# Loading the second sample of each tile from SyncE's queue instead of GpSimd's

## The chip, the cores and the metric

The kernel runs on one core of a Trainium2 chip. The metric is the device time of one execution in microseconds (us), the median of the runs shown. The core has five engines that run on their own and meet through semaphores: TensorE (PE), VectorE (DVE), ScalarE (ACT), GpSimd (POOL) and SyncE (SP). SP, ACT and POOL each issue DMAs from an instruction stream that is worked off in order; "SPq" in a row is SP's stream.

## The reference, cut to what matters

```
# x (128, 64, 1024), ids (128,) with values 0..15, w (16, 1024, 1024), all float32
y = einsum('bsi,boi->bso', x, w[ids])            # each sample with its own expert
h = einsum('bsd,nrd->nbsr', y, lora_A)           # 8 adapters of rank 16
lora_out = einsum('nbsr,nor->bso', h, lora_B * (2 * lora_weights)[:, None, None])
out = x + (y @ W.T + bias + lora_out)
```

## The kernel before, in words

**Two products.** The first product multiplies each sample by its expert's matrix and stores the result, y, to a scratch tensor in HBM. The second multiplies every y by one matrix `weff`, which the kernel folds at the start from W and the adapters: `lora_sb` is stored to `weff` by ACT, and POOL adds W to it with eight DMAs that accumulate (line 290).

**Slots and tiles.** The samples are sorted by expert, and two samples of the same expert share a slot of 128 rows (2 x 64 tokens). There are 72 slots. The experts that occur are numbered by rank; with the inputs used, ranks 0 to 15 take 5, 5, 4, 4, 5, 4, 4, 3, 3, 6, 4, 6, 3, 3, 3 and 5 slots. That makes 67 slots in use, 0 to 66; slots 67 to 71 are empty, but their x tiles are loaded and prepared like the others and PE runs two short matmuls for each. Then come 64 tiles of the second product; the text numbers them on from the slots, so that tile 72 is the first of them ("the first y tile"). `weff` is treated as rank 16.

**A tile.** The x of one slot is a tile: half h = 0 holds its first sample, h = 1 the second. Each half comes in four DMAs (`load_sample`, line 163, one DMA per block of 32 partitions). Two raw buffers, `x_raw`, take turns, so the load of tile n waits until tile n - 2 has been transposed (`x_turned`). DVE transposes a tile into `x_turn` (line 517, four instructions), ACT rounds it to `x_hi` (line 325, two), and DVE takes the difference `x_lo` (line 524, two). Then it is ready for PE. `x_hi` and `x_lo` have four buffers. DVE waits for both halves before the first transpose.

**An expert.** A matrix comes in four loads of 1 MB (load 0 to load 3), each of four 256 KB DMAs, issued by SP (`load_expert`, line 175). Two raw buffers take turns, so load 0 of a rank can go out when DVE has transposed six of the eight chunks of the rank before, load 1 when it has transposed all eight, load 2 when it has transposed chunks 0 and 1 of this rank, load 3 after chunks 2 and 3. DVE transposes a chunk (line 427), ACT rounds it to `w_hi` (line 317), DVE takes the difference `w_lo` (line 497). The matrices have two buffers, so rank r + 1 is prepared while PE uses rank r.

**The order of the work.** Each engine has a loop over the slots, written out by hand. DVE in slot s does `prepare_x(s + 3)` and then, if slot s is the first of a rank r > 0 ("opens"), `prepare_w` of rank r + 1. ACT in slot s rounds tile s + 3, rounds the matrix if the slot opens, and then moves slot s's result out of PSUM and stores it (`move_y`, line 338; this is ACTIVATE line 342 and two DMAs, line 345). SP goes through the slots with `load_next_expert` (line 217): it reads `slot_opens` from a table in memory, and if the slot opens it reads the rank and the expert's number and issues `load_expert`, with its waits. POOL goes through the tiles with `load_x` (line 277): for each half it reads the sample's number (`entry`, line 160), waits for the raw buffer and issues four DMAs. When SP has been through the slots it loads the y tiles from the scratch tensor (`load_y`, line 189).

**PE.** A slot in use is 48 matmuls, hi by hi, lo by hi and hi by lo for 8 blocks and two halves of the output columns (`products`, lines 619 to 621). The first half waits for the matrix's first four chunks, the second half for all eight. Before them PE waits for the tile (`x_ready`) and for the slot four before to have been moved out.

Of the kernel before, what the change touches and what calls it, by code (L numbers as in the profile page):

```python
# [23 lines left out]
def grouped_adaln_ffn_kernel(nc, x, ids, w, lora_a, lora_b, base_w, bias, lora_weights, out):  # L24
# [4 lines left out]
    SAMPLES, TOK, D = x.shape  # L29
# [14 lines left out]
    RING = 4  # L44
# [5 lines left out]
    with ctx:  # L50
# [123 lines left out]
        def _(sp):  # L174
# [11 lines left out]
            def one(tensor, i):  # L186
                return tensor[bass.ds(i, 1)].rearrange("a s n -> (a s) n")

            def load_y(t, group, u):

                b = (SLOTS + u) % 2
                pos = [entry(sp, order_pos, 2 * t + h, POS - 1) for h in range(2)]


                last = [u + EXPERTS // 2 - (p if isinstance(group, int) else 0) for p in range(2)]
                stores = [sp.snap(group * (32 * RING // 2) + 16 + 32 * (last[p] // 2 + 1))
                          for p in range(2)]
                turned = sp.snap(2 * (t + SLOTS) - 2)
                for p in range(2):
                    sp.wait_ge(stored[p], stores[p])  # L200

                sp.wait_ge(x_turned, turned)
                for h in range(2):
                    sp.dma_start(x_raw[b][:, 2 * h:2 * h + 2, :].rearrange("p m n -> p (m n)"),
                                 y_scr[bass.ds(pos[h], 1)].rearrange("a q (j m) n -> (a q j) (m n)", m=2)
                                 ).then_inc(y_loaded[b], 16)
# [28 lines left out]

            sp.dma_start(ids_i[:, :], ids.rearrange("(s a) -> s a", a=1)).then_inc(ids_loaded, 16)
            load_expert(0, w[0], range(0, LOADS // 2))
            load_expert(0, w[0], range(LOADS // 2, LOADS))
            sp.wait_ge(tables, 1)
            load_rank(1)  # L240
            with sp.Fori(0, SLOTS - AHEAD) as slot:
                load_next_expert(slot)
            for u in range(AHEAD):
                load_y(u, 0, u)
                load_next_expert(SLOTS - AHEAD + u)
# [26 lines left out]
        @block.gpsimd  # L272
        def _(pool):
            nc.gpsimd.iota(iota_i[:, :], [[1, POS]], base=0, channel_multiplier=0).then_inc(iotas, 1)
            nc.gpsimd.iota(chan_i[:, :], [[0, 1]], base=0, channel_multiplier=1).then_inc(iotas, 1)

            def load_x(n, b):
                for h in range(2):
                    sample = entry(pool, slot_sample, 2 * n + h, SAMPLES - 1)
                    load_sample(pool, n, b, h, sample)  # L280

            pool.wait_ge(tables, 1)
            for n in range(AHEAD):
                load_x(n, n % 2)
            for p in range(2):

                pool.wait_ge(stored[p], 16)
            for f in range(FOLDS):
                rows = slice(f * P, (f + 1) * P)
                pool.dma_start(weff[rows, :], base_w[rows, :], accum_op=ALU.add,  # L290
                               max_dma_last_dim=4 * D).then_inc(weff_ready, 16)
            load_x(AHEAD, AHEAD % 2)
            with pool.Fori(RING // 2, SLOTS // 2) as g:
                for b in range(2):
                    load_x(2 * g + b, b)
            pool.wait_ge(bias_loaded, 16)
            with pool.Fori(0, TILES // 2) as g:
                for b in range(2):

                    pool.wait_ge(rest_loaded[b], g * 32 + 32)  # L300
                    nc.gpsimd.tensor_tensor(stage[b][:, :], stage[b][:, :],  # L301
                                            bias_sb, ALU.add).then_inc(rest_biased, 1)
# [376 lines left out]
```

## Time and profile before

| what | value |
|---|---|
| time, median of 3 runs | 1586.28 us (1584.52 to 1587.72) |
| the profiled execution: its own time | 1586.28 us |
| the profiled execution: span from first to last instruction | 1584.6 us |
| PE busy | 1501.5 us (95%) |
| DVE, ACT, POOL busy | 779.5, 385.8, 468.4 us |
| mean granted TensorE clock | 0.981 |
| DMA | 257.74 MB, mean 163 GB/s |

Busy times are sums over the span. PE is busy nearly throughout, so what counts are the stretches in which it is not, and which engine ends each of them. A mean granted clock of 0.981 means that PE ran at its lower level for short stretches only.

### The profile page before, as it was taken

How to read it: one execution, taken by the hardware profiler on the slowest of the kernel's cores; microseconds unless marked ns; L12 is line 12 of the kernel's file. 1: busy time of each engine (PE TensorE's matmuls, PEld its weight loads, DVE VectorE, ACT ScalarE, POOL GpSimd, SP SyncE). 2: the span in 40 equal slices, each digit the busy share in tenths (PEclk: the TensorE clock that was granted, in tenths of full speed). 3: DMA queues.
4: the chain of work that ended last, by engine and by line, in shares of the span. 5: the costliest groups of instructions: out<-in, count | busy, mean ns of one | idle time of the engine just before them, and what ended most of it. 6: DMA issues, size and time to landing. Idle time of an engine off the chain costs nothing.

```text
span 1584.6 us, 28098 instructions
## 1 busy us (share of the span) xinstructions
PE 1501.5 (95%) x6356; PEld 1199.5 (76%) x6357; DVE 779.5 (49%) x1202; ACT 385.8 (24%) x492; POOL 468.4 (30%) x655
## 2 busy tenths in 40 slices
PE   3939999999999999999995999999999999999998
PEld 1628888888888888888874888888888888888886
DVE  3745576646677666466674333333333333333331
ACT  1423343333333433333343111010101010110100
POOL 2325433344233334523332312222221212121211
PEclk9969999999999999999997999999999999999999
DMA  8996688767888877778866655555555555555553
GB/s 133 247 216 165 170 192 176 173 174 180 192 188 193 191 170 182 184 163 198 182 142 200 173 139 143 142 136 146 132 146 137 141 141 141 141 141 139 144 132 79
DMA packets 181733, 257.74 MB, mean 163 GB/s; under 512 B 30928, under 2 KB 137424, under 8 KB 181712
## 3 DMA queue, kind: packets, MB, share of 16 engines
q1 hardware_dynamic: 102944, 138.97, 38.0%
q10 hardware_dynamic: 59184, 76.57, 19.4%
q0 software_dynamic: 19584, 41.98, 9.7%
q14 instruction: 15, 0.12, 0.0%
q8 instruction: 6, 0.10, 0.0%
HBM read 181.93 MB, written 79.69 MB: 165 GB/s over the span
## 4 chain that ended last, share of the span: by engine, by line
PE 81%; DMA 5%; DVE 4%; issue 3%; ACT 2%; ACTq 2%; SPq 1%; DVEq 1%; POOL 0%; POOLq 0%
PE ps L619 27%; PE ps L620 27%; PE ps L621 27%; DMA w_raw<-in_L_cond_weight_dram 3%; DVE w_turn L427 1%; DVE w_lo L497 1%; DMA x_raw<-in_x_dram 1%; ACTq L307 1%; ACT w_hi L317 1%; DMA weff<-lora_sb 1%; DVE x_turn L517 1%; SPq L183 1%; DMA w_raw<-weff 1%; ACT lora_sb L358 0%; DMA coef<-_L_ffn_lora_weights_dram 0%
## 5 line engine op out<-in xcount | busy, mean ns | idle before, releaser
L619 PE MATMUL ps<-w_hi,x_hi 128*128 x2096 | 832.9, 397 | 34.8 <-ACT stage L342 29.8
L620 PE MATMUL ps<-w_lo,x_hi 128*128 x2096 | 831.8, 397 | 0.0
L621 PE MATMUL ps<-w_hi,x_lo 128*128 x2096 | 831.6, 397 | 0.0
L619 PEld LDWEIGHTS ps<-w_hi,x_hi 128*128 128x128 f32 x2096 | 395.7, 189 | 132.8 <-issue 37.1
L620 PEld LDWEIGHTS ps<-w_lo,x_hi 128*128 128x128 f32 x2096 | 395.7, 189 | 95.8 <-issue 0.2
L621 PEld LDWEIGHTS ps<-w_hi,x_lo 128*128 128x128 f32 x2096 | 395.5, 189 | 95.8
L170 POOL DMA_DIRECT2D x_raw<-in_x_dram x576 | 309.6, 561 | 517.0 <-DVE x_turn L517 362.3
L325 ACT ACTIVATE x_hi<-x_turn 128x512 fp32r<-128x512 f32 x272 | 160.0, 626 | 769.4 <-DVE x_turn L517 467.7
L301 POOL TENSOR_TENSOR stage<-stage,w_raw 128x1024 f32<-128x1024 f32 x64 | 154.0, 2406 | 566.5 <-DMA stage<-in_x_dram 566.5
L517 DVE STREAM_TRANSPOSE x_turn<-x_raw 128x256 f32<-128x256 f32 x544 | 193.8, 415 | 163.5 <-DMA x_raw<-in_x_dram 114.6
L524 DVE TENSOR_TENSOR x_lo<-x_turn,x_hi 128x512 fp32r<-128x512 f32 x272 | 177.4, 689 | 172.5 <-ACT x_hi L325 171.2
L566 DVE TENSOR_TENSOR stage<-ps,stage 128x1024 f32<-128x1024 f32 x64 | 78.4, 1225 | 336.4 <-PE ps L621 329.5
L427 DVE STREAM_TRANSPOSE w_turn<-w_raw 128x1024 f32<-128x1024 f32 x136 | 167.2, 1240 | 93.7 <-DMA w_raw<-in_L_cond_weight_dram 62.6
L317 ACT ACTIVATE w_hi<-w_turn 128x1024 f32 (+1 forms) x136 | 144.3, 1061 | 262.2 <-DVE w_turn L427 262.0
L497 DVE TENSOR_TENSOR w_lo<-w_turn,w_hi 128x1024 f32 (+1 forms) x136 | 162.4, 1194 | 27.7 <-ACT w_hi L317 27.4
L342 ACT ACTIVATE stage<-ps 128x1024 f32<-128x1024 f32 x72 | 73.5, 1021 | 87.1 <-PE ps L621 53.4
L637 PE MATMUL ps<-x_hi 128*128 128x512 f32 x10 | 4.3, 532 | 14.3 <-DVE x_lo L524 14.3
L606 PE MATMUL ps<-a_sb,bt_sb 128*128 128x512 f32 x32 | 15.9, 662 | 1.3 <-ACT bt_sb L354 1.3
L595 PE MATMUL ps<-ident,b_sb 128*128 128x128 f32 x8 | 2.0, 428 | 14.3 <-DMA coef<-_L_ffn_lora_weights_dram 14.3
L606 PEld LDWEIGHTS ps<-a_sb,bt_sb 128*128 128x128 f32 x32 | 6.8, 216 | 10.0 <-issue 8.1
L637 PEld LDWEIGHTS ps<-x_hi 128*128 128x128 f32 x10 | 2.1, 237 | 16.1 <-issue 15.9
L595 PEld LDWEIGHTS ps<-ident,b_sb 128*128 128x128 f32 x8 | 1.6, 224 | 14.5 <-DMA coef<-_L_ffn_lora_weights_dram 14.5
(73 smaller groups left out, 36.0 us busy)
## 6 DMA issues: line engine op xcount, KB each, us to landing
w_raw<-in_L_cond_weight_dram SPq DMA_DIRECT2D x256, 256.0 KB, 5.8
x_raw<-in_x_dram POOLq DMA_DIRECT2D x576, 64.0 KB, 3.0
y_scr<-stage ACTq DMA_DIRECT2D x144, 256.0 KB, 4.0
x_raw<-y_scr SPq DMA_DIRECT2D x128, 256.0 KB, 2.7
stage<-in_x_dram SPq DMA_DIRECT2D x128, 256.0 KB, 3.7
out_dram<-stage ACTq DMA_DIRECT2D x128, 256.0 KB, 2.9
weff<-lora_sb ACTq DMA_DIRECT2D x2, 2048.0 KB, 12.6
weff<-in_L_ffn_W_dram POOLq DMA_DIRECT2D x8, 512.0 KB, 14.7
```

Source lines behind the costliest of these rows:

```text
L170: eng.dma_start(x_raw[b][BLK * q:BLK * (q + 1), 2 * h:2 * h + 2, :], rows[:, :, q * SEG:(q + 1) * SEG]).then_inc(x_loaded[h][b], 16)
L301: nc.gpsimd.tensor_tensor(stage[b][:, :], stage[b][:, :], bias_sb, ALU.add).then_inc(rest_biased, 1)
L317: nc.scalar.activation(dst, w_turn[c % TURN][:, :, :], COPY).then_inc(w_rounded, 1)
L325: nc.scalar.activation(x_hi[b][:, h * KT // 2:(h + 1) * KT // 2, :], x_turn[h][:, :, :], COPY).then_inc(x_rounded, 1)
L427: nc.vector.transpose(w_turn[c % TURN][:, :, :].rearrange("p t (m j) -> p m t j", j=BLK), w_raw[load % 2][:, part * P // BLK:(part + 1) * ...
L497: tt(lo, w_turn[c % TURN][:, :, :], hi, ALU.subtract).then_inc(w_ready, 1)
L517: last = nc.vector.transpose(x_turn[h][:, :, s * TOK:(s + 1) * TOK].rearrange("p t (j m) -> p m t j", m=2), x_raw[raw][:, 2 * s:2 * s + 2, ...
L524: tt(x_lo[b][:, ts, :], x_turn[h][:, :, :], x_hi[b][:, ts, :], ALU.subtract).then_inc(x_ready, 1)
L566: tt(stage[u % 2][:, :], ps[u][:, :], stage[u % 2][:, :], ALU.add).then_inc(out_added, 1)
L619: mm(ps[b][:, cols], x_hi[b][:, t, :], hi, start=t == 0, stop=False)
L620: mm(ps[b][:, cols], x_hi[b][:, t, :], lo, start=False, stop=False)
L621: last = mm(ps[b][:, cols], x_lo[b][:, t, :], hi, start=False, stop=t == KT - 1)
```

## The change

POOL now loads only the first half (h = 0) of each tile, four DMAs instead of eight. The second half is issued by SP from the same stream that loads the experts. In SP's loop the second half of tile s + 4 stands ahead of `load_next_expert(s)`; the first four tiles stand in between the parts of the prologue. The waits are the same ones as before: each half of tile n waits until tile n - 2 has been transposed. No buffer, no size and no other engine's order is changed.

```diff
@@ -186,6 +186,11 @@
             def one(tensor, i):
                 return tensor[bass.ds(i, 1)].rearrange("a s n -> (a s) n")
 
+            def load_second_x(n, b):
+
+                sample = entry(sp, slot_sample, 2 * n + 1, SAMPLES - 1)
+                load_sample(sp, n, b, 1, sample)
+
             def load_y(t, group, u):
 
                 b = (SLOTS + u) % 2
@@ -235,11 +240,18 @@
 
             sp.dma_start(ids_i[:, :], ids.rearrange("(s a) -> s a", a=1)).then_inc(ids_loaded, 16)
             load_expert(0, w[0], range(0, LOADS // 2))
+            sp.wait_ge(tables, 1)
+            for n in range(2):
+                load_second_x(n, n)
             load_expert(0, w[0], range(LOADS // 2, LOADS))
-            sp.wait_ge(tables, 1)
+            load_second_x(2, 0)
             load_rank(1)
-            with sp.Fori(0, SLOTS - AHEAD) as slot:
-                load_next_expert(slot)
+            load_second_x(3, 1)
+            with sp.Fori(0, (SLOTS - RING) // 2) as g:
+                for b in range(2):
+                    load_second_x(2 * g + (RING + b), b)
+                    load_next_expert(2 * g + b)
+            load_next_expert(SLOTS - RING)
             for u in range(AHEAD):
                 load_y(u, 0, u)
                 load_next_expert(SLOTS - AHEAD + u)
@@ -274,14 +286,13 @@
             nc.gpsimd.iota(iota_i[:, :], [[1, POS]], base=0, channel_multiplier=0).then_inc(iotas, 1)
             nc.gpsimd.iota(chan_i[:, :], [[0, 1]], base=0, channel_multiplier=1).then_inc(iotas, 1)
 
-            def load_x(n, b):
-                for h in range(2):
-                    sample = entry(pool, slot_sample, 2 * n + h, SAMPLES - 1)
-                    load_sample(pool, n, b, h, sample)
+            def load_first_x(n, b):
+                sample = entry(pool, slot_sample, 2 * n, SAMPLES - 1)
+                load_sample(pool, n, b, 0, sample)
 
             pool.wait_ge(tables, 1)
             for n in range(AHEAD):
-                load_x(n, n % 2)
+                load_first_x(n, n % 2)
             for p in range(2):
 
                 pool.wait_ge(stored[p], 16)
@@ -289,10 +300,10 @@
                 rows = slice(f * P, (f + 1) * P)
                 pool.dma_start(weff[rows, :], base_w[rows, :], accum_op=ALU.add,
                                max_dma_last_dim=4 * D).then_inc(weff_ready, 16)
-            load_x(AHEAD, AHEAD % 2)
+            load_first_x(AHEAD, AHEAD % 2)
             with pool.Fori(RING // 2, SLOTS // 2) as g:
                 for b in range(2):
-                    load_x(2 * g + b, b)
+                    load_first_x(2 * g + b, b)
```

## Rows read from the trace of the kernel before

**Rows 1.** The page's first part: busy time, share of the span, instructions.
```profile
PE 1501.5 (95%) x6356; PEld 1199.5 (76%) x6357; DVE 779.5 (49%) x1202; ACT 385.8 (24%) x492; POOL 468.4 (30%) x655
```

**Rows 2.** Stretches: start:end, us, busy us of each engine (instructions), PE's clock, DMA share, GB/s.
```profile
0.00:112.00 112.00, 57.33 (x202) 39.02 (x203) 57.31 (x105) 30.88 (x36) 28.43 (x55) 0.90 0.90 198
...
200.00:300.00 100.00, 100.00 (x430) 80.55 (x429) 67.86 (x87) 38.66 (x44) 36.30 (x68) 1.00 0.78 184
...
830.00:870.00 40.00, 22.67 (x82) 16.63 (x81) 20.27 (x46) 15.56 (x21) 11.36 (x22) 0.74 0.68 198
```

**Rows 3.** PE's waits after 60 us: us in total, times, longest.
```profile
PE ps L619 <- ACT stage L342: 29.8, 2, 27.6
```

**Rows 4.** PE's timeline: start, duration, instruction [idle before it <- releaser].
```profile
824.62 0.49 PE L619 MATMUL ps<-w_hi,x_hi 128*128 x1 [2.21 <-ACT stage L342]
...
837.46 1.09 PE L637 MATMUL ps<-x_hi 128*128 128x512 f32 x4
...
859.06 0.79 PE L619 MATMUL ps<-w_hi,x_hi 128*128 x1 [3.03 <-DVE x_lo L524]
```

**Rows 5.** DVE's timeline, slots 53 to 63: tile 58, tile 59, rank 14, and on.
```profile
708.39 1.43 DVE L517 STREAM_TRANSPOSE x_turn<-x_raw 128x256 f32<-128x256 f32 x4 [0.76 <-DVE x_lo L524]
...
715.35 1.42 DVE L517 STREAM_TRANSPOSE x_turn<-x_raw 128x256 f32<-128x256 f32 x4 [3.26 <-DMA x_raw<-in_x_dram]
...
719.22 2.37 DVE L427 STREAM_TRANSPOSE w_turn<-w_raw 128x1024 f32<-128x1024 f32 x2 [1.06 <-issue]
...
745.22 1.43 DVE L517 STREAM_TRANSPOSE x_turn<-x_raw 128x256 f32<-128x256 f32 x4 [0.52 <-DVE x_lo L524]
...
758.38 2.37 DVE L427 STREAM_TRANSPOSE w_turn<-w_raw 128x1024 f32<-128x1024 f32 x2 [1.04 <-issue]
...
786.33 1.43 DVE L517 STREAM_TRANSPOSE x_turn<-x_raw 128x256 f32<-128x256 f32 x4 [0.47 <-DVE x_lo L524]
...
796.52 2.37 DVE L427 STREAM_TRANSPOSE w_turn<-w_raw 128x1024 f32<-128x1024 f32 x2 [1.26 <-issue]
...
822.01 1.29 DVE L524 TENSOR_TENSOR x_lo<-x_turn,x_hi 128x512 fp32r<-128x512 f32 x2 [0.60 <-ACT x_hi L325]
```

**Rows 6.** DVE's timeline, slots 32 to 38: tile 36, rank 9, tile 39, rank 10, tile 41.
```profile
466.13 1.43 DVE L517 STREAM_TRANSPOSE x_turn<-x_raw 128x256 f32<-128x256 f32 x4 [0.50 <-DVE x_lo L524]
...
476.22 2.37 DVE L427 STREAM_TRANSPOSE w_turn<-w_raw 128x1024 f32<-128x1024 f32 x2 [1.11 <-issue]
...
503.76 1.43 DVE L517 STREAM_TRANSPOSE x_turn<-x_raw 128x256 f32<-128x256 f32 x4 [1.34 <-issue]
...
513.37 2.37 DVE L427 STREAM_TRANSPOSE w_turn<-w_raw 128x1024 f32<-128x1024 f32 x2 [1.21 <-issue]
...
538.98 1.29 DVE L524 TENSOR_TENSOR x_lo<-x_turn,x_hi 128x512 fp32r<-128x512 f32 x2 [0.61 <-ACT x_hi L325]
```

**Rows 7.** SP's stream, 732 to 737 us: count, ns min/median/max, first to last start.
```profile
L161 SPq TENSOR_LOAD <-slot_opens x1: 268/268/268, 731.8 to 731.8; - x1
...
L183 SPq DMA_DIRECT2D w_raw<-in_L_cond_weight_dram x4: 316/316/319, 734.6 to 736.1; - x4
```

**Rows 8.** The first chunk of load 2, ranks 14 and 15 (DVE's timeline).
```profile
729.51 1.25 DVE L427 STREAM_TRANSPOSE w_turn<-w_raw 128x1024 f32<-128x1024 f32 x1 [1.49 <-DMA w_raw<-in_L_cond_weight_dram]
...
769.64 1.25 DVE L427 STREAM_TRANSPOSE w_turn<-w_raw 128x1024 f32<-128x1024 f32 x1 [2.46 <-DMA w_raw<-in_L_cond_weight_dram]
```

**Rows 9.** DMAs into w_raw, 683 to 760 us, each from issue to landing.
```profile
DMA to landing us min/median/max: 3.4/5.2/7.4
```

**Rows 10.** ACT's timeline, empty slots: move, round, move.
```profile
854.02 1.02 ACT L342 ACTIVATE stage<-ps 128x1024 f32<-128x1024 f32 x1 [0.35 <-issue]
...
856.80 1.15 ACT L325 ACTIVATE x_hi<-x_turn 128x512 fp32r<-128x512 f32 x2 [1.75 <-DVE x_turn L517]
858.36 1.02 ACT L342 ACTIVATE stage<-ps 128x1024 f32<-128x1024 f32 x1 [0.42 <-issue]
```

**Rows 11.** DVE's timeline, prologue: the first chunk of rank 1's load 2.
```profile
97.10 1.25 DVE L427 STREAM_TRANSPOSE w_turn<-w_raw 128x1024 f32<-128x1024 f32 x1 [20.89 <-DMA w_raw<-in_L_cond_weight_dram]
```

## The prediction

> **What bounds the kernel now.** I read the page's busy times first: PE is busy for 95% of the span [rows 1]. So I looked for the stretches where it is not, in the stretches table and in PE's waits and timeline. In full flow PE starts 430 matmuls in 100 us [rows 2], or 11.2 us for a slot of 48. It stands still in three places: 27.6 us in the prologue [rows 3], 2.2 us ahead of slot 66 [rows 4], and from the end of slot 66 at 837.5 us to the first y tile at 859.1 us, 21.6 us in which only the five empty slots run [rows 4]. Slot 66 itself takes 837.46 - 824.62 = 12.8 us instead of 11.2, because PE's granted clock falls after a pause (0.74 on average over 830 to 870 us, 1.00 in full flow [rows 2]); I count 1.6 us for each new pause. After 870 us nothing of the change is left: the y tiles were SP's before.
>
> Counting back from slot 65's end, 824.62 - 2.21 = 822.4 us, slot s starts at 822.4 - 11.2 x (66 - s): slot 41 at 542.4, slot 62 at 777.6.
>
> Next, DVE's timeline, as DVE prepares what PE needs. Where a rank has only three slots (33.6 us of PE), DVE's round of one matrix and three tiles is longer: the rounds begin at 719.22, 758.38 and 796.52 us [rows 5], 39.2 and 38.1 us apart. So DVE falls behind PE, from slot 53 to slot 66, where tile 66 is ready at 822.01 + 1.29 = 823.3 us and PE starts on it 1.3 us later (its branch and register reads). Short ranks come a first time in slots 31 to 36; there tile 41 is ready at 538.98 + 1.29 = 540.3 us [rows 6], 2.1 us before PE wants it. These two places decide.
>
> **What the change takes away.** In such a round DVE waits for the third tile, 3.26 us in the row shown [rows 5]: POOL needs eight issues after the first tile has been transposed. With four issues on each of two engines, this wait goes. That alone is a gain.
>
> **What it adds.** A wait in front of the next matrix. In SP's stream the second half of tile s + 4 now stands ahead of `load_next_expert(s)`, and it waits until tile s + 2 has been transposed. Queued behind that wait are loads 0 and 1 of the next expert, and DVE waits for those. Now SP runs ahead through the slots that don't open: load 0 of rank 15 goes out at 734.6 us [rows 7] and is wanted at 758.38 [rows 5], a cover of 24 us. With the change load 0 cannot go out until the second tile of the round (58, 61, 64) has been transposed. From there to landing:
> - four more issues at 0.5 us (four take 734.6 to 736.1 from first to last start, [rows 7]): 2.0 us;
> - reading `slot_opens`, the rank and the expert, up to the first DMA, 731.8 to 734.6 [rows 7]: 2.8 us;
> - landing. Load 2 is the same 1 MB issued into an idle queue as soon as chunks 0 and 1 are transposed: 719.22 + 2.37 = 721.6 to 729.5 is 7.9 us, 758.38 + 2.37 = 760.75 to 769.64 is 8.9 us [rows 5, 8]. The quickest single DMA in this stretch takes 3.4 us [rows 9], which with 1.5 us to the last issue gives 4.9 us as the lower end. I take 8.0, as these rows are the same load.
>
> Sum D = 12.8 us; ends 9.7 and 13.7. In the row the matrix began 719.22 - (708.39 + 1.43) = 9.4 us after the second tile was transposed. So the x wait of 3.3 us goes and a wait of over 6 us comes in its place: 3.4 us net. The later loads: load 1 follows load 0 on the same queue and comes 1.5 us too late for chunk 2, of which the wait for load 2 gives most back; +0.5 us a round (ends 0 and 1.0).
>
> The Trainium skill (DMA: Bandwidth & Descriptors, section Bandwidth, Measured) gives 6.15 us for a transfer of 1 MB, where the rows give 7.9 and 8.9; by it D would be about 11 us and the sum below about zero, an estimate from that page.
>
> **First place, slots 31 to 41** [rows 6]. Tile 36 is transposed at 466.13 + 1.43 = 467.6; + 12.8 gives the matrix of rank 9 at 480.4 (now 476.2). From there to tile 39 transposed is 503.76 + 1.43 - 476.22 = 29.0, + 0.5: 509.9. + 12.8: the matrix of rank 10 at 522.7 (now 513.4). Then 26.9 + 0.5 to tile 41 ready: 550.1. PE starts at 551.4 instead of 542.4: **+9.0 us**, and **+1.6** for the clock. The six slots of ranks 9 and 11 let DVE catch up, so the loss is not carried as a lag into the second place, only as a shift.
>
> **Second place, slots 53 to 66** [rows 5]. Tile 58 transposed at 709.8, rank 14 at 722.6 (now 719.2); + 26.0 + 0.5 + 1.43 tile 61 transposed at 750.5; rank 15 at 763.3 (now 758.4); + 27.95 + 0.5 + 1.43 tile 64 at 793.2; rank 16 at 806.0 (now 796.5); + 26.8 + 0.5 tile 66 ready at 833.3. PE starts slot 66 at 834.6 instead of 824.6: **+10.0 us**. Rank 15, late by 5 us, makes PE wait in slot 62 too, but that lies inside these 10 us.
>
> **The empty slots, a gain.** Now each waits for its tile from POOL. With two issuers the tiles are there, and ACT is next: one move and one round a slot, 858.36 - 854.02 = 4.34 us [rows 10]. The first y tile is rounded in the turn after the third move: 0.4 + 2 x 4.34 + (856.80 - 854.02) = 11.9 us after slot 66's end, and PE starts 859.06 - 856.80 = 2.3 us later [rows 4, 10]: a pause of 14.1 us instead of 21.6, **-7.5 us**.
>
> **Prologue.** PE's 27.6 us end when rank 1 and tile 3 behind it are prepared, and rank 1's load 2 is 20.89 us late [rows 3, 11], because it shares the DMA engines with the eight accumulating DMAs. The second halves of tiles 3 and 4 (0.5 MB) now come behind rank 1's last load; at 198 GB/s [rows 2] that takes up to 2.6 us from in front of it. Between 0 and -2.6: **-1**. Expert 0's loads 2 and 3 come eight issues (4 us) later; DVE wants them only after the adapters' coefficients have come in, so this costs nothing, and 4 us if that cover were gone.
>
> In the rest PE is the bound. A four-slot rank gives D one more tile's time, so its matrix comes at most a microsecond later, where DVE's lead covers it. POOL's saved issues are worth nothing there.
>
> **Sum.** -1 + 9.0 + 1.6 + 10.0 - 7.5 = +12.1 us on a span of 1584.6. The profiled execution took 1586.28 us, which is also the median, so 1598.4 us, 0.8% slower.
>
> **The rivals.**
> - **The load lands quickly** (D from 9.7 to 11.5). For it: the matrix would come into a queue with less in it; against it: the two rows. At D = 9.7 and no extra in the round, rank 10 begins at 515.9, PE at slot 41 waits 1.7 + 1.6 us, slot 66 starts 0.8 us earlier, and with -7.5 and -1 the sum is -6, 1580 us. At D = 10.9 it is about 0, 1587 us.
> - **No new wait: the issuers were the limit** (the other side). If SP reached load 0 as early as now, the x waits would go and nothing come for them; then slot 66 never waits (-2.2 - 1.6), and with -7.5 and -1 it is 1574 us. It decides if D is under about 7 us. Against it: 4.8 us of D are issue and reads.
> - **The wait is paid only once.** If the round before slot 41 had a lead that the rows don't show, only the second place is left: -1 + 10.0 - 7.5, 1588 us.
> - **It costs more** (landing 8.9 us, 1 us a round, no gain in the prologue): +11.8 + 1.6 + 14.2 - 7.5 = +20, 1606 us.
>
> **How the numbers follow.** The forecast with the dearer case 0.66; quick landing 0.18, half of it gains and half is no change; no new wait 0.06; paid only once 0.08, which is no change; 0.02 for a loss by something else. About 0.2%, 3.2 us, is what a measurement of this kernel tells from no change. So slower 0.68, same 0.17, faster 0.15. The range goes from 1582 (quick landing, nearly its end) to 1607 us (the dearer case).
>
> **What would show it.** DVE's transpose of a new matrix (line 427) in slots 34, 37, 56, 59 and 62 waits for a DMA into w_raw, 5 to 8 us each, where none is waited for now; the wait of the third tile for x_raw is gone; load 0 of rank 15 goes out within 5 us of tile 61's transpose; PE pauses before slot 41 by about 9 us and before slot 66; the pause at the empty slots is about 14 us and its tiles wait for ACT. Wrong would be the forecast if those waits were under 3 us, or if PE did not pause before slot 41.

## The result: 38.5 us slower, and the profile after

The changed kernel takes 1624.33 us (median of 4 runs, 1622.72 to 1629.48); the kernel before took 1585.79 us beside it. The ratio is 1.0246, 95% interval [1.0229, 1.0264]. The forecast was +12.1 us with a range up to 1607 us: the sign is right, the size is wrong by a factor of three and the time lies outside the range. The profiled execution has a span of 1620.3 us against 1584.6, and a mean granted clock of 0.975 against 0.981. Some executions are in a slower state, and times and ratios here are of the others: one execution of `g1_prologue` (3016.6 us) and one of `g2_loop` (1693.2 us) are left out.

First the page: busy times (answer to [rows 1]), the shares of the chain that ended last, DVE's line that transposes the matrices (busy, mean ns | idle before it and what ended it), and the x loads of the two issuers with their median time to landing.

```profile
PE 1514.8 (93%) x6356; PEld 1206.6 (74%) x6357; DVE 778.5 (48%) x1202; ACT 383.8 (24%) x492; POOL 314.9 (19%) x367
...
PE 45%; SPq 20%; DMA 16%; issue 8%; DVE 7%; ACT 2%; ACTq 1%; DVEq 0%
...
L438 DVE STREAM_TRANSPOSE w_turn<-w_raw 128x1024 f32<-128x1024 f32 x136 | 167.2, 1240 | 197.6 <-DMA w_raw<-in_L_cond_weight_dram 179.3
...
x_raw<-in_x_dram SPq DMA_DIRECT2D x288, 64.0 KB, 3.1
x_raw<-in_x_dram POOLq DMA_DIRECT2D x288, 64.0 KB, 2.6
```

The same chain in the kernel before, and DVE's lines for the matrices and for x:

```profile
PE 81%; DMA 5%; DVE 4%; issue 3%; ACT 2%; ACTq 2%; SPq 1%; DVEq 1%; POOL 0%; POOLq 0%
...
L517 DVE STREAM_TRANSPOSE x_turn<-x_raw 128x256 f32<-128x256 f32 x544 | 193.8, 415 | 163.5 <-DMA x_raw<-in_x_dram 114.6
...
L427 DVE STREAM_TRANSPOSE w_turn<-w_raw 128x1024 f32<-128x1024 f32 x136 | 167.2, 1240 | 93.7 <-DMA w_raw<-in_L_cond_weight_dram 62.6
```

PE made up 81% of that chain and SP's stream 1%. Now PE has 45%, SP's stream 20% and DMAs 16%: for over a third of the span the chain runs through SP's stream and DMAs. DVE's waits for expert loads rose from 62.6 to 179.3 us, while its waits for x loads fell from 114.6 to 32.6 us. The change does what it says for x, and pays for it with the matrices.

PE's waits after 60 us (total, times, longest; answer to [rows 3]):

```profile
PE ps L630 <- ACT stage L353: 45.9, 5, 26.6
PE ps L630 <- DVE w_lo L508: 19.9, 7, 4.5
PE ps L648 <- DVE x_lo L535: 7.7, 2, 3.9
PE ps L630 <- DVE x_lo L535: 3.4, 1, 3.4
```

PE's timeline, the starts after some of these pauses (answer to [rows 4]; the idle time is in brackets):

```profile
105.11 0.79 PE L630 MATMUL ps<-w_hi,x_hi 128*128 x1 [26.63 <-ACT stage L353]
...
563.63 0.79 PE L630 MATMUL ps<-w_hi,x_hi 128*128 x1 [7.13 <-ACT stage L353]
...
867.34 0.79 PE L630 MATMUL ps<-w_hi,x_hi 128*128 x1 [7.70 <-ACT stage L353]
...
895.36 0.79 PE L630 MATMUL ps<-w_hi,x_hi 128*128 x1 [3.41 <-DVE x_lo L535]
```

These are the restart after the prologue, slots 41 and 66, and the first y tile. All pauses over 0.3 us between the restart and slot 66: slot 22 0.81, slot 31 3.68, slot 34 0.35 and 3.90 (the second at its second half, which waits for the later chunks), slot 37 4.54 and 2.40, slot 41 7.13, slot 59 2.18, slot 62 4.06 and 2.48, slot 66 7.70. That is 39.2 us in eleven pauses; before it was 2.2 us in one.

The granted clock after such a pause, in stretches (columns as in [rows 2]): behind the pause before slot 41, and in full flow.

```profile
563.60:577.60 14.00, 13.97 (x53) 11.21 (x54) 7.40 (x17) 6.37 (x9) 6.41 (x12) 0.87 0.78 224
...
200.00:300.00 100.00, 100.00 (x430) 80.54 (x429) 60.69 (x82) 34.33 (x41) 17.07 (x32) 1.00 0.77 173
```

The first y tile starts at 895.36 instead of 859.06 us [rows 4], 36.3 us later; the span is 35.7 us longer, so the loss is complete at that point. The 36.3 us divide like this:

| part | before | after | difference | forecast |
|---|---|---|---|---|
| PE's restart after the prologue | 114.33 | 105.11 | -9.2 | -1 |
| pauses from there to slot 66 | 2.2 | 39.2 | +37.0 | +19.0 |
| PE's work from there to slot 66, without the pauses (clock) | 708.1 | 723.0 | +14.9 | +1.6 |
| slot 66's start to the first y tile | 34.4 | 28.0 | -6.4 | -7.5 |

### The profile page after: what moved, and what is told of

Same layout as the page of the kernel before. It is cut to its first block, busy times and chain, and to the rows that moved or that the text cites. A ratio compares the mean times of both kernels' runs of the same rounds, so it can differ in the third digit from the quotient of the medians.

```text
span 1620.3 us, 28129 instructions
## 1 busy us (share of the span) xinstructions
PE 1514.8 (93%) x6356; PEld 1206.6 (74%) x6357; DVE 778.5 (48%) x1202; ACT 383.8 (24%) x492; POOL 314.9 (19%) x367
## 3 DMA queue, kind: packets, MB, share of 16 engines
q1 hardware_dynamic: 125984, 157.86, 40.9%
## 4 chain that ended last, share of the span: by engine, by line
PE 45%; SPq 20%; DMA 16%; issue 8%; DVE 7%; ACT 2%; ACTq 1%; DVEq 0%
PE ps L630 15%; PE ps L631 15%; PE ps L632 15%; DMA w_raw<-in_L_cond_weight_dram 14%; SPq L170 9%; SPq L161 5%; SPq L183 5%; DVE w_turn L438 3%; DVE w_lo L508 3%; DVE x_turn L528 1%; ACT w_hi L328 1%; DMA w_raw<-weff 1%; ACTq L318 1%; DMA weff<-lora_sb 1%; ACT lora_sb L369 0%
## 5 line engine op out<-in xcount | busy, mean ns | idle before, releaser
L170 POOL DMA_DIRECT2D x_raw<-in_x_dram x288 | 155.8, 574 | 700.3 <-DVE x_turn L528 650.4
L438 DVE STREAM_TRANSPOSE w_turn<-w_raw 128x1024 f32<-128x1024 f32 x136 | 167.2, 1240 | 197.6 <-DMA w_raw<-in_L_cond_weight_dram 179.3
L617 PEld LDWEIGHTS ps<-a_sb,bt_sb 128*128 128x128 f32 x32 | 7.0, 223 | 10.5 <-issue 8.6
L301 POOL DMA_DIRECT2D weff<-in_L_ffn_W_dram x8 | 6.7, 1897 | 18.2 <-DMA weff<-lora_sb 18.2
L369 ACT ACTIVATE lora_sb<-ps 128x1024 f32<-128x1024 f32 x8 | 8.2, 1021 | 4.0 <-PE ps L617 4.0
```

Source lines behind the costliest of these rows:

```text
L170: eng.dma_start(x_raw[b][BLK * q:BLK * (q + 1), 2 * h:2 * h + 2, :], rows[:, :, q * SEG:(q + 1) * SEG]).then_inc(x_loaded[h][b], 16)
L438: nc.vector.transpose(w_turn[c % TURN][:, :, :].rearrange("p t (m j) -> p m t j", j=BLK), w_raw[load % 2][:, part * P // BLK:(part + 1) * ...
```

## Where the new wait comes from

DVE's timeline in a four-slot rank (slots 14 to 18) and in the round of rank 9 to rank 10, tiles 38 to 40, of which [rows 6] show tile 39 and the matrix for before:

```profile
245.92 2.37 DVE L438 STREAM_TRANSPOSE w_turn<-w_raw 128x1024 f32<-128x1024 f32 x2 [10.45 <-DMA w_raw<-in_L_cond_weight_dram]
...
294.17 2.37 DVE L438 STREAM_TRANSPOSE w_turn<-w_raw 128x1024 f32<-128x1024 f32 x2 [9.44 <-DMA w_raw<-in_L_cond_weight_dram]
...
519.54 1.43 DVE L528 STREAM_TRANSPOSE x_turn<-x_raw 128x256 f32<-128x256 f32 x4 [0.96 <-DVE x_lo L535]
...
523.85 1.43 DVE L528 STREAM_TRANSPOSE x_turn<-x_raw 128x256 f32<-128x256 f32 x4 [0.47 <-DVE x_lo L535]
...
536.79 2.37 DVE L438 STREAM_TRANSPOSE w_turn<-w_raw 128x1024 f32<-128x1024 f32 x2 [9.28 <-DMA w_raw<-in_L_cond_weight_dram]
...
541.80 1.25 DVE L438 STREAM_TRANSPOSE w_turn<-w_raw 128x1024 f32<-128x1024 f32 x1 [1.06 <-DMA w_raw<-in_L_cond_weight_dram]
```

The third tile no longer waits for its x (0.47 us behind the work before it, where a third tile in [rows 5] had 3.26 us behind a DMA, and this one had 1.98 us). The matrix waits 9.28 us. The second tile is transposed at 519.54 + 1.43 = 520.97, the matrix begins at 536.79: D = 15.8 us instead of 12.8. And the first two rows are 48.25 us apart, in a rank of four slots that PE works off in 4 x 11.2 = 44.8 us; the rounds of the other four-slot ranks take 49.4 to 50.5 us.

The chain that ended last, from the first tile's transpose to load 1 (start, duration, what):

```profile
515.27 1.43 DVE x_turn L528 x4
516.86 0.59 SPq L170
...
519.21 0.56 SPq L170
...
522.01 0.58 SPq L170
522.79 0.57 SPq L170
...
528.17 0.34 SPq L183
...
531.71 10.07 DMA w_raw<-in_L_cond_weight_dram
```

The chain doesn't enter SP's stream at the second tile, where the prediction began to count, but at the first, at 516.70. SP issues four x DMAs of the one tile (until 519.8, 3.1 us), goes through its reads (2.2 us), issues four of the next (2.8 us; the second tile had been transposed 1.0 us before the first of them), reads again (3.3 us), and sends the first DMA of load 0 at 528.17. That is 7.2 us after the second tile, where the prediction had 2.0 + 2.8 = 4.8. Load 0 lands 8.6 us later, where it had 8.0.

## The experiments

Each ratio is to the kernel before, run on the same chip. The diffs are cut; they leave out the bookkeeping of semaphores, and for `g1_prologue` the matching edit on POOL.

**The two parts of the change apart.** `g1_prologue`: SP loads the second halves of tiles 0 to 2 only, in the places of the changed kernel; the loop is the one of before. `g2_loop`: SP loads the second halves from tile 3 on; the prologue is the one of before.

```diff
             load_expert(0, w[0], range(0, LOADS // 2))
-            load_expert(0, w[0], range(LOADS // 2, LOADS))
             sp.wait_ge(tables, 1)
+            for n in range(2):
+                load_second_x(n, n)
+            load_expert(0, w[0], range(LOADS // 2, LOADS))
+            load_second_x(2, 0)
             load_rank(1)
```

> Only the prologue is changed, by another cut than the one refused: SP loads the second halves of tiles 0 to 2 (on semaphores of their own), POOL everything from tile 3 on, and SP's loop is the one before. If the gain of the prologue stands on its own, PE restarts near 106 us instead of 114 and the time is 1576 to 1580 us; if it is lost again later or is within the spread of the kernel before, 1583 to 1585 us.

> The other part alone: POOL loads both halves of tiles 0 to 2, SP the second halves from tile 3 on, in the order of the changed kernel. All of the loss should be here: 1624 us if the prologue's gain doesn't survive, 1631 us if it does; 1584 us if the loop had no part in it.

The prologue alone gave 1577.9 us, 0.9960 [0.9944, 0.9976]; the loop alone 1627.8 us, 1.0268 [1.0247, 1.0288]. By these ratios the one is worth -6.3 us and the other +42.5 us, together +36, and the whole is +39. The parts add up within their intervals, and the whole loss is the loop's. With the prologue alone PE restarts at 105.22 us, as in the changed kernel; with the loop alone at 112.83.

Why the prologue gains can be read in the chain, 10 to 40 us. In the kernel before:

```profile
16.78 3.51 ACTq L308
...
23.65 6.46 DMA coef<-_L_ffn_lora_weights_dram
```

With the prologue part alone, the chain:

```profile
16.13 0.60 ACTq L322
...
20.07 2.29 DMA coef<-_L_ffn_lora_weights_dram
```

and SP's timeline, the x halves and then load 2 of expert 0:

```profile
19.10 6.61 SPq L172 DMA_DIRECT2D x_raw<-in_x_dram  x8
25.75 2.06 SPq L185 DMA_DIRECT2D w_raw<-in_L_cond_weight_dram  x4
```

Before, SP issued load 2 of expert 0 at 15.2 us, just when ACT issues the adapters' loads: one of ACT's issues takes 3.51 us, and the last coefficients land at 30.1. Now SP waits for the tables and issues x first, load 2 goes out 10.5 us later, ACT's issue takes 0.60 us and the coefficients are in at 22.4. The folding of `weff` and all that hangs on it starts 7.7 us earlier.

`e4_tables` asks whether the wait for the tables alone is enough.

```diff
             load_expert(0, w[0], range(0, LOADS // 2))
-            load_expert(0, w[0], range(LOADS // 2, LOADS))
             sp.wait_ge(tables, 1)
+            load_expert(0, w[0], range(LOADS // 2, LOADS))
             load_rank(1)
```

> The kernel before with one wait moved: SP waits for the tables ahead of expert 0's loads 2 and 3 instead of behind them. If the prologue's gain comes from load 2 no longer running beside ACT's loads of the adapters, it is all here: PE's restart at about 106 us, 1577 us. If it comes from splitting x, it is 1586 us.

It gave 1583.91 us, 0.9993 [0.9984, 1.0003], no difference. The chain says why, and then SP's timeline:

```profile
16.18 0.80 ACTq L308
...
20.32 7.82 DMA coef<-_L_ffn_lora_weights_dram
```

```profile
18.10 1.81 SPq L183 DMA_DIRECT2D w_raw<-in_L_cond_weight_dram  x4
```

ACT's issue is quick now, but load 2 goes out at 18.1 us, beside the last coefficient DMA (20.3 us), which takes 7.82 us. So the gain goes with load 2 being out of the way of both, as it is behind the x halves. No run sent load 2 as late without x halves in front of it, so their part in the gain beyond this delay is not shown.

**The order on SP.** `e3_swap` puts the next expert ahead of the second x half.

```diff
                 for b in range(2):
-                    load_second_x(2 * g + (RING + b), b)
                     load_next_expert(2 * g + b)
+                    load_second_x(2 * g + (RING + b), b)
```

> The changed kernel with the two lines of SP's loop in the other order, the next expert ahead of the second half of tile s + 4. One group of x issues less stands ahead of load 0, and its wait is one tile earlier. By the theory a round of three slots falls from 43.9 to about 38.6 us, four-slot rounds are PE's again, and with the gains of the prologue (9) and of the empty slots (7) the time is about 1570 us. If it is the x traffic on SP's DMA queue that slows the load (80 packets a DMA where POOL's have 32), the wait for load 0 stays at 9 us and the time above 1610 us.

It took 1582.83 us, 0.9987 [0.9978, 0.9997]: one exchange of two lines takes off 41 us. So the loss is a matter of what is queued ahead of the experts on SP. But the 1570 us expected didn't come: tile s + 4 now stands behind the experts' own waits, and load 0 of the next rank still waits behind x halves of earlier slots. DVE at rank 10:

```profile
508.58 2.37 DVE L438 STREAM_TRANSPOSE w_turn<-w_raw 128x1024 f32<-128x1024 f32 x2 [4.44 <-DMA w_raw<-in_L_cond_weight_dram]
```

4.44 us of the wait are left, the three-slot round is 40.0 us (43.8 in the changed kernel, 39.2 and 38.1 in [rows 5]), and the four-slot round is back at 44.8. PE still pauses 2.8, 2.7 and 4.2 us in the two places.

**The wait alone.** `e5_wait` is the kernel before, POOL issuing all of x, in which SP waits as in the changed kernel but issues nothing for x. If D is 12.8 us without the four issues, it should cost what the prediction says.

```diff
             load_rank(1)
-            with sp.Fori(0, SLOTS - AHEAD) as slot:
-                load_next_expert(slot)
+            with sp.Fori(0, (SLOTS - RING) // 2) as g:
+                for b in range(2):
+                    n = 2 * g + (RING + b)
+                    sp.wait_ge(x_turned, 2 * n - 2)
+                    load_next_expert(2 * g + b)
+            load_next_expert(SLOTS - RING)
```

> The kernel before with the wait alone put into SP's loop: ahead of the next expert of slot s SP waits until tile s + 2 is transposed, and issues no x DMA. By the theory (wait and issues in series) load 0 comes 2.8 + 8 us behind that transpose, a three-slot round is at most 1 to 2 us longer than before, a four-slot one about 1 us, and the time is 1586 to 1596 us. If the wait's place alone made the loss, it is above 1615 us.

It took 1635.35 us, 1.0327 [1.0309, 1.0345]: the wait without the work is dearer than the whole change, and my expectation was wrong by 40 us. DVE's timeline at the same rank, then SP's expert DMAs from 528 to 545 us (ns min/median/max of an issue, first and last start):

```profile
532.70 1.43 DVE L521 STREAM_TRANSPOSE x_turn<-x_raw 128x256 f32<-128x256 f32 x4 [1.87 <-DMA x_raw<-in_x_dram]
...
542.55 2.37 DVE L431 STREAM_TRANSPOSE w_turn<-w_raw 128x1024 f32<-128x1024 f32 x2 [7.03 <-DMA w_raw<-in_L_cond_weight_dram]
```

```profile
L183 SPq DMA_DIRECT2D w_raw<-in_L_cond_weight_dram x8: 316/358/1516, 532.0 to 538.3; - x8
```

The first DMA of load 0 goes out 3.6 us after the second tile's transpose, as the removed issues want it, but it lands 10.5 us after that, and single issues stretch to 1.5 us. D is 14.1 us; the third tile waits for x as before the change. So both waits stand in one round, 44.9 us for three slots, and 51.4 for slots 14 to 18. What the saved issues give, the landing takes back: the landing isn't a constant of the load.

`e7_half` gives SP two of the four blocks of each second half and POOL the other two.

```diff
-                load_sample(sp, n, b, 1, sample)
+                load_sample(sp, n, b, 1, sample, range(2))
...
                 load_sample(pool, n, b, 0, sample)
+                sample = entry(pool, slot_sample, 2 * n + 1, SAMPLES - 1)
+                load_sample(pool, n, b, 1, sample, range(2, QUADS), 2)
```

> The changed kernel with half of the moved DMAs: SP issues two of the four blocks of a second half, POOL the other two. The waits in SP's stream stay, its x issues are halved, 1.5 us less in each group and 3 us less in front of load 0. By the theory a three-slot round takes 41 us instead of 43.9 and the time is about 1592 to 1600 us. If the wait alone counts, it stays near 1624 us.

1626.98 us, 1.0265 [1.0248, 1.0282], the same as the whole change. DVE at rank 10:

```profile
537.58 2.37 DVE L441 STREAM_TRANSPOSE w_turn<-w_raw 128x1024 f32<-128x1024 f32 x2 [7.96 <-DMA w_raw<-in_L_cond_weight_dram]
```

D is 14.7 us, and the third tile waits 1.35 us again. Up to the first expert DMA it is 4.6 us instead of 7.2, so SP's issues are what the first part of D is made of; but the load then lands after 10.1 us instead of 8.6. D is 1.1 us shorter, and the round of three slots, 44.8 us, is 1 us longer.

**One DMA for a half.** If the number of issues is what costs, one DMA of 256 KB in place of four of 64 KB should help. `f1_one_pool` has it in the kernel before, `f2_one_sp` in the changed kernel, `f3_one_swap` in the one with the swapped order, `f4_one_wait` in the one with the wait alone.

```diff
-            rows = x[bass.ds(sample, 1)].rearrange("a (j m) n -> (a j) m n", m=2)
-            for q in range(QUADS):
-                eng.dma_start(x_raw[b][BLK * q:BLK * (q + 1), 2 * h:2 * h + 2, :],
-                              rows[:, :, q * SEG:(q + 1) * SEG]).then_inc(x_loaded[h][b], 16)
+            rows = x[bass.ds(sample, 1)].rearrange("a (j m) (q n) -> (a q) j m n", m=2, q=QUADS)
+            eng.dma_start(x_raw[b][:, 2 * h:2 * h + 2, :], rows).then_inc(x_loaded[h][b], 16)
```

> The kernel before, but each half of a tile comes in one DMA of 128 partitions instead of four of 32; POOL issues two a tile instead of eight and SP's stream is untouched. If POOL's issue time is what holds the third tile of a round and the tiles of the empty slots, the waits for x_raw go, and with them the pause before slot 66 (about 4 us with its clock) and 7 us at the empty slots: about 1575 us. If the tiles wait for the buffer or the transfer, it is 1585 us.

> The changed kernel with one DMA a half: SP's group of x issues is 0.8 us instead of 3.1, its waits stay. From the second tile's transpose load 0 then needs 0.8 + 3.1 + 8.6 = 12.5 us instead of 15.8, a three-slot round 40.5 instead of 43.9: about 1590 us. If the wait's place and a slower landing are what count, load 0 lands 10 us or more after its first issue and the time stays above 1610 us.

> The swapped order with one DMA a half. Load 0 is released by the first tile's transpose and stands behind 0.8 us of issue: it is there before DVE wants it in every round. About 1568 us, the lowest so far; if it is not under 1578 us, something else than the issue in front of load 0 holds the swapped order at 1583.

> The wait alone in SP's loop (as in the run with 1635 us), with all x on POOL in one DMA a half. It takes POOL's many small DMAs from beside load 0. If they are what stretched its issue and landing from 8 to 10 or 11 us, a three-slot round falls from 44.5 to about 41 us and the time to 1590 to 1605 us; if they are not, it stays near 1635 us.

All four missed: 1597.23 us, 1.0076 [1.0050, 1.0101]; 1672.07 us, 1.0567 [1.0536, 1.0597]; 1623.49 us, 1.0242 [1.0225, 1.0260]; 1719.13 us, 1.0853 [1.0835, 1.0871]. Each is slower than the same kernel with four DMAs, by 12, 48, 41 and 84 us. The page of the first (median us to landing):

```profile
x_raw<-in_x_dram POOLq DMA_DIRECT2D x144, 256.0 KB, 7.9
y_scr<-stage ACTq DMA_DIRECT2D x144, 256.0 KB, 6.2
```

In the kernel before these are 3.0 us (64 KB each) and 4.0 us. The one DMA lands much later, and so do ACT's stores of y (6.2 us); the median of the expert DMAs stays at 5.8. In the one with the wait alone, SP's expert issues and DVE's matrix at rank 10:

```profile
L181 SPq DMA_DIRECT2D w_raw<-in_L_cond_weight_dram x8: 320/562/1305, 533.5 to 539.6; - x8
```

```profile
547.48 2.37 DVE L429 STREAM_TRANSPOSE w_turn<-w_raw 128x1024 f32<-128x1024 f32 x2 [9.85 <-DMA w_raw<-in_L_cond_weight_dram]
```

The first issue is at 533.5 and load 0 is in at 547.5: 14 us, on the same bytes. So here the form in which x is loaded changes how long load 0 takes. The Trainium skill (DMA: Bandwidth & Descriptors, section Why a DMA increments its semaphore by 16 and not by 1) says that the number of DMA engines a DMA runs on is the largest up to 16 that divides the slowest dimension of both sides; in the one-DMA form that dimension is the 4 blocks, which by that page would put 256 KB on four engines, an estimate. The longer landing agrees with that, but no run here shows the number of engines.

**What stretches the landing.** The last two runs cut each x load from tile 4 on to a quarter of its data, with the number of DMAs unchanged, so they leave that part of x out: `h1_wait_less_x` in the kernel with the wait alone, `h4_less_x` in the changed kernel.

```diff
+            j, m = (BLK, 2) if isinstance(n, int) else (BLK // 2, 1)
             for q in range(QUADS):
-                eng.dma_start(x_raw[b][BLK * q:BLK * (q + 1), 2 * h:2 * h + 2, :],
-                              rows[:, :, q * SEG:(q + 1) * SEG]).then_inc(x_loaded[h][b], 16)
+                eng.dma_start(x_raw[b][BLK * q:BLK * q + j, 2 * h:2 * h + m, :],
+                              rows[0:j, 0:m, q * SEG:(q + 1) * SEG]).then_inc(x_loaded[h][b], 16)
```

> This is the wait-only kernel (the kernel before, with SP's loop waiting as in the changed one but issuing no tile load), with each x load from tile 4 on cut to a quarter of its data (16 of 32 partitions, one of two rows); it leaves that part of x out, the number of DMAs is unchanged. In the wait-only kernel load 0 took 3.6 us from the second tile's transpose to its first issue and 10.5 us from there to landing, and the three-slot round 44.8 us. Theory A, the tile loads that GpSimd puts on the same DMA engines stretch the landing of load 0: landing 8 to 8.5 us, the three-slot round 41 to 42 us, the whole about 1600 us. Theory B, the landing is set by what the expert loads and the y stores put there themselves: landing stays 10 us or more, the round 44 us, the whole about 1630 us.

> This is the changed kernel with each x load from tile 4 on cut to a quarter of its data, on both issuers; it leaves that part of x out, the number of DMAs is unchanged. In the changed kernel the matrix comes 15.8 us after the second tile of a three-slot round is transposed, 7.2 us of it SP's issues and reads up to the first issue, 8.6 us the landing. Theory A, SP's serial stream is the larger part: the 7.2 us stay, the landing falls to some 8 us, the round is shorter by under 1 us, the whole 1612 to 1622 us. Theory B, the data of the tile loads is what delays the matrix: landing under 7 us, the round shorter by 2 us or more, the whole under 1605 us.

1600.16 us, 1.0099 [1.0082, 1.0116], and 1593.72 us, 1.0068 [1.0051, 1.0085]: 35 and 31 us less than with the whole of x. DVE at rank 10, in the first and then in the second:

```profile
522.11 2.37 DVE L432 STREAM_TRANSPOSE w_turn<-w_raw 128x1024 f32<-128x1024 f32 x2 [6.55 <-DMA w_raw<-in_L_cond_weight_dram]
```

```profile
496.70 1.43 DVE L529 STREAM_TRANSPOSE x_turn<-x_raw 128x256 f32<-128x256 f32 x4 [0.96 <-DVE x_lo L536]
...
511.85 2.37 DVE L439 STREAM_TRANSPOSE w_turn<-w_raw 128x1024 f32<-128x1024 f32 x2 [6.95 <-DMA w_raw<-in_L_cond_weight_dram]
```

and SP's x DMAs in the second (count, ns min/median/max of an issue):

```profile
L171 SPq DMA_DIRECT2D x_raw<-in_x_dram x288: 315/318/2522, 19.1 to 848.4; - x144
```

In the first, load 0 goes out at 512.9 and lands 9.2 us later (10.5 with all of x), and the three-slot round falls from 44.9 to 42.2 us. For the time theory A holds, for the landing it lies between the two. In the second the surprise is the last row: the median issue of an x DMA on SP takes 318 ns, where the changed kernel's takes 573 ns. With that, SP has done the first tile's part before the second tile is transposed, and the chain begins at the second tile (498.1 us). D is 511.85 - 498.13 = 13.7 us: 6.3 to the first expert DMA at 504.43 and 7.4 for the landing, against 7.2 and 8.6. The round of three slots is 41.1 us (43.8), that of four 46.3 us (48.25). Theory B's time came, but not by its mechanism alone: a saving of 2.1 us in D is half landing and half issue. So a cut x load helps twice, in SP's time for the issue and on the DMA engines. The page's packets on SP's queue fall from 125984 to 112928, which is 48 fewer for each of the 272 cut DMAs. Bytes alone don't set the issue time, as an expert DMA of 256 KB also takes 0.32 us. How much of the landing is POOL's part and how much SP's own wasn't tried. The Trainium skill (Trainium Kernel Development and Optimization, section Key Constraints) says that DMAs issued from SP, ACT and POOL run on the same 16 DMA engines and interleave, and that several issuers save only issue time; the first of these runs agrees, as fewer bytes from POOL let SP's load land 1.3 us earlier.

**Earlier expert loads.** If the place of load 0 behind the x halves is the cause, issuing loads 0 and 1 ahead of need should cure it. `e6_lookahead` issues them two slots ahead of the slot that opens, `g3_look3` three; loads 2 and 3 stay where they are. (The second relies on ranks, but the first, having at least three slots, as in the inputs used.)

```diff
                     load_second_x(2 * g + (RING + b), b)
-                    load_next_expert(2 * g + b)
+                    load_part(2 * g + b, range(LOADS // 2, LOADS))
+                    load_part(2 * g + (b + 3), range(0, LOADS // 2))
```

> The changed kernel, but SP issues loads 0 and 1 of an expert two slots earlier, behind the slot's second half of x, and loads 2 and 3 where they were. By the theory the wait for load 0 is gone, and what is left are the gains: prologue 9, empty slots 7, no pause before slot 66 (4): about 1566 us. If the x traffic slows the loads, each round still has several us of wait for chunks, and it is above 1600 us. It relies on every rank but the first taking at least two slots, as in the inputs used.

> Loads 0 and 1 are issued three slots ahead instead of two. With two (1616 us) no matrix was waited for, but the last tile of each round waited 11 to 15 us for its second half, which stood behind those 2 MB in SP's DMA queue. Three slots ahead the 2 MB go out while DVE still prepares the matrix before, as in the kernel before. If a queue is worked off in order, those waits fall to 5 us or less in ranks of four slots and more, and the time to 1580 to 1592 us. If the wait for x had another cause, it stays above 1605 us. It relies on every rank but the first taking at least three slots, as in the inputs used.

Two slots ahead gave 1616.58 us, 1.0207 [1.0190, 1.0224], far from the 1566 expected. DVE's timeline:

```profile
296.30 1.43 DVE L551 STREAM_TRANSPOSE x_turn<-x_raw 128x256 f32<-128x256 f32 x4 [11.42 <-DMA x_raw<-in_x_dram]
...
300.18 2.37 DVE L461 STREAM_TRANSPOSE w_turn<-w_raw 128x1024 f32<-128x1024 f32 x2 [1.06 <-issue]
```

The matrix doesn't wait any more, but the tile before it waits 11.42 us for its second half, which stands behind loads 0 and 1. The wait has only moved. The chain shows where most of it is spent: from 277.1 us SP reads its tables for 4.4 us and then issues the eight expert DMAs until 286.8 (single ones take 1.07 us); the x half goes out from 287.96 on, and its last DMA lands 5.9 us after its issue, where the median of x on SP is 3.1 in the changed kernel. Three slots ahead:

```profile
275.12 1.43 DVE L549 STREAM_TRANSPOSE x_turn<-x_raw 128x256 f32<-128x256 f32 x4 [5.17 <-DMA x_raw<-in_x_dram]
...
283.35 2.37 DVE L459 STREAM_TRANSPOSE w_turn<-w_raw 128x1024 f32<-128x1024 f32 x2 [1.00 <-issue]
```

The 2 MB now go out while DVE is still busy with the matrix before, and the wait for x is 5.2 us here; ranks of five and six slots keep waits of 12.7 to 14.2 us, which PE's time covers. It takes 1576.58 us, below the 1580 to 1592 expected, 0.9948 [0.9931, 0.9965]: 0.5% faster than the kernel before and 3% faster than the change. No other kernel of this study is faster, but the prologue part alone reaches 1577.9 us, 0.9960 [0.9944, 0.9976], and the two intervals overlap.

## Why the prediction was wrong, step by step

- **The new wait and its place: right.** Load 0 and load 1 stand behind a wait for the second tile, DVE waits for the matrix instead of for the third tile, and PE pauses before slots 41 and 66. The expected signs were 5 to 8 us of wait in slots 34, 37, 56, 59 and 62; they are 9.3 to 9.6 us, and waits of 9.4 to 11.2 us stand in slots 14, 18, 23, 27 and 31 as well. The first DMA of rank 15's load 0 goes out 8.5 us after tile 61's transpose, not within 5.
- **D = 12.8 us: the term that failed.** It measured 15.8. "Four more issues at 0.5 us" took its price from 256 KB expert DMAs [rows 7]; a 64 KB x DMA on SP follows its neighbour every 0.76 us, its issue alone taking 0.57. (In the kernel before, POOL issued the same DMAs at 0.56 us each, by the page's mean.) And the two tiles' groups stand in series: SP is still busy with the first tile's when the second is transposed. Together that is 7.2 us up to the first expert DMA, not 4.8. The landing, 8.0 taken from a load into "an idle queue", was 8.6, and changes with the x loads beside it (7.4 with a quarter of x, 10.5 with the wait alone, 14 with one DMA per half). The upper end of 13.7 held neither part.
- **"A four-slot rank gives D one more tile's time": wrong, the second step that failed.** The wait is always for the tile before the last in front of the matrix, so D starts there whatever the rank's length. The prediction's own numbers said so: rank 9 to rank 10 was 522.7 - 480.4 = 42.3 us for three slots, and one more tile is 4.3 us, thus 46.6, over PE's 44.8. That sum was never formed. With the true D the four-slot rounds take 48.3 to 50.5 us, 3.4 us or more above what PE needs, and there are four such ranks (2, 3, 5 and 6) ahead of the short ones, so that PE first pauses at slot 22 and DVE arrives at the short ranks with no lead. Where D is 13.7 us, the four-slot round is 46.3 us, PE first pauses for more than 0.3 us at slot 37, and the kernel takes 1593.7 us; where the swap takes the wait away, the round is 44.8 us and the loss is gone. How much each of the two steps cost is an estimate: D = 15.8 put into the prediction's own sums adds 2 x 3.0 us to the first place and 3 x 3.0 to the second, 15 us; the first place is then +15.0 where 22.8 were measured, and these 7.8 us go to the four-slot ranks. The second place would be +19.0, above the 14.2 measured, so the split is rough.
- **First place +9.0, second place +10.0: both too small, by these two steps.** Up to slot 41 the pauses are 22.8 us, from there to slot 66 16.4 us, of which 2.2 were there before, so 14.2 are new.
- **+1.6 us for the clock: right for one pause, wrong in their number.** Behind the pause before slot 41 the granted clock is 0.87 over 14 us, a mean between the two levels of 1.2 and 2.4 GHz. But the sum held it once. Between the restart and slot 66 lie eight pauses of more than 2 us, and PE's work there takes 14.9 us longer, 1.9 us for each; behind the 0.81 us pause the clock stayed at 1.00.
- **The empty slots: near in size, -6.4 us instead of -7.5, but not by the mechanism forecast.** The last three starts there are 4.99 and 4.63 us apart, where the forecast took 4.34 and let the tiles wait for ACT. DVE still waits for DMAs at the end:

```profile
881.33 1.42 DVE L528 STREAM_TRANSPOSE x_turn<-x_raw 128x256 f32<-128x256 f32 x4 [1.76 <-DMA x_raw<-in_x_dram]
...
892.25 1.43 DVE L528 STREAM_TRANSPOSE x_turn<-x_raw 128x256 f32<-128x256 f32 x4 [1.92 <-DMA x_raw<-y_scr]
```

The chain from 870 to 888 us runs through SP's stream alone: its groups of four x DMAs start 5.5 and 5.4 us apart (869.29, 874.83, 880.23). So SP, not ACT, sets the pace there, and that the size came out near is in part luck.
- **The prologue: the wrong cause.** The forecast looked at rank 1's load 2, which still comes 21.4 us late. The gain of 9.2 us goes with expert 0's load 2, which no longer meets the adapters' loads: 7.7 us of it are there when the coefficients land. In the comparison of whole runs this part is 6.3 us.
- **The figure of the Trainium skill** (DMA: Bandwidth & Descriptors, section Bandwidth, Measured), 6.15 us for 1 MB, by which the sum would have been about zero. The page has it for one DMA issued from GpSimd and counts only the time in which the DMA engines are busy. The load here is four DMAs from SP beside other traffic, and from its first issue it took 8.6 us to land (7.4 to 14 over the runs), so the measurement decides against it as a price.

The dearer rival (1606 us) was nearest. It raised the landing, but by 0.9 us, and shared the step of the four-slot ranks with the forecast.

## What to carry to other kernels

When work is put into the stream of another engine, walk that stream from the event which frees its first waiting item, not from the last one, and price each issue from rows of the same shape of DMA. When a new delay sits in a loop, write its round for every length of the loop that occurs and set it against what the bounding engine takes for that length; a delay "covered" in the long rounds must be shown by that sum. And try the pieces of such a change alone: here the three edits of the prologue held the gain and the loop held the loss.

## What the runs showed of the hardware

- The time of an issue on SP depends on the DMA: 0.32 us for a 256 KB expert DMA, 0.57 us for a 64 KB x DMA of 32 partitions with two rows each, 0.32 us for the same with 16 partitions and one row, and 0.61 to 0.64 us for 256 KB of x in one DMA.
- POOL issues that one DMA in 1.33 us, against 0.53 us for each of the four. Four small DMAs land in 3.0 us each, the one in 7.9.
- Single issues stretch to 1.5 us where expert loads stand back to back with x loads from POOL.
- A 64 KB x DMA issued on SP right behind 2 MB of expert landed 5.9 us after its issue; the median is 3.1 us.
- Where SP's 1 MB load came just before or beside eight small DMAs of ACT, the last of these took 6.5 and 7.8 us to land; where it came behind x halves, 2.3 us. One of ACT's issues took 3.5 us in the first case, 0.8 and 0.6 in the others.
